# Keys and values of batch 0 of the second context attention are made in the retention

## The chip, the cores and the metric

The kernel runs on one core of a Trainium2 chip. The time is that of the device, in microseconds, from one launch of the whole program; the comparison uses the median of several runs. TensorE (PE in the profile; PEld is its weight load), VectorE (DVE), ScalarE (ACT), GpSimd (POOL) and SyncE (SP) run side by side, each in the order of its own program, and wait for one another on semaphores.

## The reference, cut to what matters

The model is a chain of six residual blocks on a stream x of 8 batches x 64 tokens x 256 features; the context `ctx_1024` has 8 batches x 256 tokens x 256 features.

```python
x = x + _L0_xattn_ref(_layernorm(x), ctx_1024, ...)            # first context attention
x = x + _L0_attn_ref(_layernorm(x), Wq, Wk, Wv, Wg, Wo, gn)    # retention
x = x + _L0_ffn_ref(_layernorm(x), W1, b1, W2, b2, ...)        # two experts with perturbed weights
x = x + _L1_xattn_ref(_layernorm(x), ctx_1024, ctx_1024, mask, Wq, bq, Wk, bk, Wv, bv, Wo, bo)
x = x + _L1_attn_ref(_layernorm(x), ...)                       # causal self-attention
x = x + _L1_ffn_ref(_layernorm(x), ...)                        # eight experts, two per token
```

Two blocks matter here. The retention ends, for each token, in an output of 512 values that is scaled by its root mean square and by a gate, and then multiplied by `Wo` (`o = rmsnorm(o, gn) * silu(x @ Wg)`, `return o @ Wo`). The second context attention (`_L1_xattn_ref`) has 16 heads of 16 features; its keys and values, `ctx_1024 @ Wk + bk` and `ctx_1024 @ Wv + bv`, depend on the context and the weights alone and not on x.

## The kernel before

All data are float32. The 512 tokens are 4 tiles of 128 (two halves of two tiles). One function per engine (`@block.tensor`, `@block.scalar`, ...) lists that engine's work by hand, and this list is the order in which the engine does it. A step has a name, such as `("dK", 3)`: the letter is the block (a first context attention, b retention, c its feed-forward, d second context attention), the rest the step and its index.

PSUM has 8 banks. `job_order()` lists all steps that fill a bank, in TensorE's order; the n-th step gets bank n mod 8. `claim` makes TensorE wait until the step 8 places earlier has been read out of its bank. `finished` makes an engine wait until a step's product is there, `written` until its copy out of the bank is done.

The names at the two places of the change:

- Retention. `retention_turned(t)` transposes the gated output of tile t (L807, step `bOT`); it waits for `b_gated`, which DVE's `gated(t)` (L1831, L1832) raises. ACT copies the result in `turned_b(t)` (L1233). `retention_projected(h)` multiplies two tiles by `Wo` (L552, step `bwo`) and waits for both copies. Before it stands a `search()` step (a bisection for a weight threshold that goes on over the whole first half of the kernel: DVE compares, L1562, TensorE counts with matmuls of one column, L573, and adds, L579). After it come the counting matmuls of the next search step, the transposes of the feed-forward's input (`cT`, L533) and its first products (`c1`, L542).
- Second context attention. A batch b needs keys `dK` (L542 on `CTX,RA`, copied with the bias into `KT` by ACT at L1096) and values `dV` (L589, copied into `VB` by ACT at L1093). `KT` and `VB` have two places each, b mod 2. The input is transposed (`dT`, L533), the queries are made (`dq`, L542 on `FT,RA`), and then `second_attention()` runs over i: scores of batch i in two pairs (`dS`, L697), the transposed probabilities of batch i-1 (`dPT`, L623), the product with the values of batch i-2 (`dO`, L711). DVE masks the scores and takes their maximum (`masked`, L1690, L1695), ACT takes exponentials and sums (L1124), DVE inverts the sums (L1703), POOL scales most of the probabilities (L2151) and ACT the rest (L1156), TensorE transposes them, and DVE copies that (L1710).

The weights `xk_w` and `xv_w` are loaded in the region `RA` once the step `("af2", 0, 1)` of the first block is done, far ahead of both places.

Of the kernel before, what the change touches and what calls it, by code (L numbers as in the profile page):

```python
# [84 lines left out]
def job_order():  # L85

    H = range(NH)
    out = []
# [89 lines left out]
    retained(3)  # L178
    out.append(("bwo", 0))
    search()  # L180
    out.extend([("bOT", 2), ("bOT", 3), ("bwo", 1)])
    search()
    out.extend([("cT", 0), ("c1", 0, 0, 0), ("c1", 0, 0, 1)])
    search()
# [13 lines left out]
    out.append(("c2", 0, 1))  # L198
    search(3)
    out.extend([("c1", 1, h, f) for h in H for f in range(4)])  # L200
    out.extend([("c2", 1, 0), ("c2", 1, 1), ("dT", 0), ("dq", 0), ("dK", 0), ("dT", 1), ("dq", 1)])
    for i in range(NB + 2):
        for s in (0, 2):
            if 0 < i <= NB:
                out.extend([("dPT", i - 1, s), ("dPT", i - 1, s + 1)])
            if i < NB:
                out.extend([("dS", i, s), ("dS", i, s + 1)])
            if s == 0 and i + 1 < NB:
                out.append(("dK", i + 1))
            if s == 0 and i > 1:  # L210
                out.append(("dO", i - 2))
            if s == 2 and i < NB:
                out.append(("dV", i))
    out.extend([("dmo", h) for h in H])
    def project(n, h, chunks):
# [52 lines left out]
def _build(nc, A, out, ctx):  # L268
# [252 lines left out]
    def _(pe):  # L521
        parts = [0]

        def loaded(*names):
            for n in names:
                pe.wait_ge(S("ld_" + n), 16)
# [152 lines left out]
        def second_attention():  # L679

            def turned_pair(b, s0):
                for s in (s0, s0 + 1):
                    pe.wait_ge(S("d_scaled"), 4 * b + s + 1)
                    if s > s0:
                        pe.wait_ge(S("d_scaled_act"), 2 * b + s // 2 + 1)
                    turned_probs(("dPT", b, s), PR[:, s, :])

            def scores_pair(b, s0):
                if s0 == 0:
                    pe.wait_ge(S("d_qd_ready"), b + 1)  # L690
                    written(pe, ("dK", b))
                for s in (s0, s0 + 1):
                    claim(pe, ("dS", b, s))
                for c in range(2):
                    for s in (s0, s0 + 1):
                        at = slice(32 * s, 32 * s + 32)
                        ins = pe.matmul(bank(("dS", b, s))[:, c * SK:(c + 1) * SK], QP[at, b % 2, c, :, :],  # L697
                                        KT[at, b % 2, c, :], start=True, stop=True)
                        if c:
                            ins.then_inc(filled(("dS", b, s)), 1)  # L700

            def pv(b):
                for s in range(4):
                    written(pe, ("dPT", b, s))
                written(pe, ("dV", b))
                ps = claim(pe, ("dO", b))
                for c in range(2):
                    for kc in range(2):
                        for s in range(4):
                            j = 4 * c + s  # L710
                            ins = pe.matmul(ps[32 * s:32 * s + 32, c * P:(c + 1) * P],  # L711
                                            VB[:, b % 2, kc, 32 * j:32 * j + 32],
                                            d_turned[b % 2][:, s, c * 256 + kc * P:c * 256 + (kc + 1) * P],
                                            start=(kc == 0), stop=(kc == 1))
                ins.then_inc(filled(("dO", b)), 1)

            for i in range(NB + 2):
                for s0 in (0, 2):
                    if 0 < i <= NB:
                        turned_pair(i - 1, s0)  # L720
                    if i < NB:
                        scores_pair(i, s0)
                    if s0 == 0 and i + 1 < NB:
                        keys("d", d_wk, i + 1)
                    if s0 == 0 and i > 1:
                        pv(i - 2)
                    if s0 == 2 and i < NB:
                        values("d", d_wv, i)

        loaded("ident", "v_w")  # L730
# [126 lines left out]
        loaded("ro_w")  # L857
        retention_projected(0)
        search()
        retention_turned(2)  # L860
        retention_turned(3)
        retention_projected(1)
        search()
# [26 lines left out]
        for h in range(NH):  # L890
            ffn_out("c1", "c2", 1, h, 4, c_hid[1], c_w2[1])

        loaded("xq_w", "xk_w", "xv_w")
        for h in range(NH):
            pe.wait_ge(S("d_z"), h + 1)
            to_fm("dT", h, Z)
            written(pe, ("dT", h))
            fm(("dq", h), d_wq, 0, FT, half[h])
            if h == 0:
                keys("d", d_wk, 0)  # L900
        second_attention()
        loaded("xo_w")
        for h in range(NH):
# [166 lines left out]
    def _(act):  # L1070
# [88 lines left out]
        def second_attention():  # L1159
            for b in range(NB):  # L1160
                for s in range(4):
# [2 lines left out]
                        act.wait_ge(S("d_rinv"), 4 * (b - 1))  # L1164
                    exponentials(b, 4, s, PR[:, s, :], s).then_inc(S("d_p"), 1)
                    if s == 1:
                        if b + 1 < NB:
                            keys("d", "xk_b", b + 1)
                        scale_last(b, 1)
                    if s == 3:  # L1170
                        values_of("d", b)
                        scale_last(b, 3)

        TABLE = "natural_log_exp_and_others"
# [86 lines left out]
        outputs_b(3)  # L1261
        norm(0)
        root(3)
        turned_b(2)
        turned_b(3)
        search()
        norm(0)
# [36 lines left out]
        norm(0)  # L1304
        norm(1)
        copy_fm(("dT", 0), FT[:, :, half[0]])
        keys("d", "xk_b", 0)
        copy_fm(("dT", 1), FT[:, :, half[1]])
        second_attention()

# [973 lines left out]
```

## Time and profile before

| what | us |
|---|---|
| median of 3 runs | 601.94 |
| lowest, highest | 601.48, 602.63 |
| the profiled execution: its own time | 601.87 |
| the profiled execution: its span | 600.1 |
| PE busy in the span | 533.2 (89%) |
| DVE busy | 429.9 (72%) |
| ACT busy | 288.3 (48%) |
| POOL busy | 113.8 (19%) |
| mean granted clock of TensorE | 0.934 of full speed |

The profiled execution takes 1.77 us outside its span, and is 0.07 us under the median. All positions in time below are microseconds from the start of the span. The granted clock has two levels in this trace, 1.00 (2.4 GHz) and 0.50 (1.2 GHz). The busy time of TensorE is not its work at full speed: at the lower level the same matmuls are busy for nearly twice as long, so a gap filled and a clock kept are read from the window table, not from the busy share.

### The profile page before, as it was taken

How to read it: one execution, taken by the hardware profiler on the slowest of the kernel's cores; microseconds unless marked ns; L12 is line 12 of the kernel's file. 1: busy time of each engine (PE TensorE's matmuls, PEld its weight loads, DVE VectorE, ACT ScalarE, POOL GpSimd, SP SyncE). 2: the span in 40 equal slices, each digit the busy share in tenths (PEclk: the TensorE clock that was granted, in tenths of full speed). 3: DMA queues.
4: the chain of work that ended last, by engine and by line, in shares of the span. 5: the costliest groups of instructions: out<-in, count | busy, mean ns of one | idle time of the engine just before them, and what ended most of it. 6: DMA issues, size and time to landing. Idle time of an engine off the chain costs nothing.

```text
span 600.1 us, 12479 instructions
## 1 busy us (share of the span) xinstructions
PE 533.2 (89%) x4922; PEld 452.6 (75%) x4922; DVE 429.9 (72%) x1184; ACT 288.3 (48%) x587; POOL 113.8 (19%) x130
## 2 busy tenths in 40 slices
PE   5789999789899986999898898887899968999997
PEld 4678888678775865788686676665789968989987
DVE  3787788768885567565795588887698885786463
ACT  3246666532425864573340566664225312975550
POOL 0225543320010000000000476876000000000000
PEclk9969999779898987888998999998899989999999
DMA  8940000000020000300003600000020002223001
GB/s 286 414 171 3 1 2 3 3 0 1 2 71 1 2 2 0 91 2 2 2 1 151 269 2 1 2 1 2 1 72 2 2 2 71 71 75 135 1 2 37
DMA packets 8394, 29.35 MB, mean 49 GB/s; under 512 B 1808, under 2 KB 3472, under 8 KB 6032
## 3 DMA queue, kind: packets, MB, share of 16 engines
q1 hardware_dynamic: 8336, 28.55, 13.1%
q8 instruction: 40, 0.66, 0.5%
q14 instruction: 18, 0.15, 0.1%
HBM read 28.02 MB, written 0.52 MB: 48 GB/s over the span
## 4 chain that ended last, share of the span: by engine, by line
PE 63%; DVE 24%; ACT 7%; issue 5%; POOL 0%; DMA 0%; SPq 0%; DVEq 0%; ACTq 0%
PE psum L561 22%; PE psum L542 13%; PE psum L603 7%; DVE PR L1690 4%; DVE RC L1562 4%; PE psum L573 4%; PE psum L552 3%; PE psum L589 2%; PE psum L650 2%; ACT PR L1124 2%; PE psum L636 2%; PE psum L772 1%; ACT RC L1104 1%; DVE FT L1630 1%; PE psum L533 1%
## 5 line engine op out<-in xcount | busy, mean ns | idle before, releaser
L1104 ACT ACTIVATE RC<-BIG,nbias 128x2048 bf16<-128x2048 uint16 x31 | 62.0, 2000 | 31.6 <-DVE nbias L1510 28.0
L1562 DVE TENSOR_SCALAR RC<-BIG,cand 128x2048 bf16<-128x2048 uint16 x93 | 67.1, 777 | 0.0
L573 PEld LDWEIGHTS psum<-onesb,RC 128*128 128x128 bf16 x1488 | 43.4, 97 | 17.0 <-issue 9.8
L573 PE MATMUL psum<-onesb,RC 128*128 128x1 bf16 x1488 | 45.3, 164 | 8.5 <-DVE RC L1562 6.9
L2151 POOL TENSOR_SCALAR PR<-PR,rinv 128x256 f32<-128x256 f32 x48 | 45.5, 962 | 25.7 <-DVE rinv L1703 25.7
L1124 ACT ACTIVATE PR<-PR,nmx 128x256 f32<-128x256 f32 x64 | 32.0, 500 | 31.7 <-DVE nmx L1695 31.6
L2123 POOL TENSOR_SCALAR PR<-PR,rinv 128x256 f32<-128x256 f32 x32 | 32.6, 1030 | 50.4 <-DVE rinv L1652 50.4
L542 PE MATMUL psum<-FT,RA 128*128 128x256 f32 x112 | 32.2, 447 | 5.7 <-ACT FT L1093 5.7
L542 PE MATMUL psum<-CTX,RA 128*128 128x256 f32 x128 | 33.8, 410 | 2.0 <-DVE PT L1710 1.0
L542 PE MATMUL psum<-FT,RC 128*128 128x256 f32 x128 | 31.6, 401 | 3.6 <-DVE RC L1603 2.2
L1086 ACT ACTIVATE lnv<-mv,eps 128x2 f32<-128x2 f32 x20 | 5.9, 294 | 57.4 <-DVE mv L1415 57.4
L542 PEld LDWEIGHTS psum<-FT,RA 128*128 128x128 f32 x112 | 24.3, 225 | 11.0 <-ACT FT L1093 7.2
L603 PE MATMUL psum<-RC,BIG 128*128 128x256 f32 x128 | 32.1, 406 | 0.0
L589 PE MATMUL psum<-RA,CTX 128*128 128x256 f32 x128 | 31.3, 387 | 0.2 <-DVE PT L1710 0.2
L542 PEld LDWEIGHTS psum<-FT,RC 128*128 128x128 f32 x128 | 24.5, 198 | 8.7 <-DVE RC L1603 3.6
L542 PEld LDWEIGHTS psum<-CTX,RA 128*128 128x128 f32 x128 | 24.8, 203 | 7.8 <-DVE PT L1710 2.2
L623 PE MATMUL psum<-ident,PR 128*128 128x128 f32 x192 | 29.3, 287 | 1.4 <-POOL PR L2151 1.4
L561 PE MATMUL psum<-RB_r,BIG_r 128*128 128x256 f32 x160 | 26.4, 298 | 3.9 <-DVE BIG_r L1998 3.9
L623 PEld LDWEIGHTS psum<-ident,PR 128*128 128x128 f32 x192 | 23.3, 147 | 7.0 <-POOL PR L2151 4.4
L589 PEld LDWEIGHTS psum<-RA,CTX 128*128 128x128 f32 x128 | 24.0, 192 | 6.0 <-issue 2.0
L1690 DVE CUSTOM_DVE_ANT_0 PR<-psum,RB,rany 128x256 f32<-128x256 f32 x64 | 28.1, 476 | 0.3 <-PE psum L697 0.3
L2142 POOL TENSOR_TENSOR KQV<-FV,hmask 128x128 f32<-128x128 f32 x16 | 6.0, 401 | 117.2 <-DVE FV L1765 117.2
(276 smaller groups left out, 1315.3 us busy)
## 6 DMA issues: line engine op xcount, KB each, us to landing
RA<-in_fw SPq DMA_DIRECT2D x8, 1024.0 KB, 4.7
RC<-in_ffn_w SPq DMA_DIRECT2D x2, 1024.0 KB, 11.3
RA<-in_lin_w SPq DMA_DIRECT2D x2, 1024.0 KB, 18.1
CTX<-in_ctx SPq DMA_DIRECT2D x1, 1792.0 KB, 15.9
rows<-in_rows SPq DMA_DIRECT2D x1, 1674.0 KB, 6.9
RB<-in_mask SPq DMA_DIRECT2D x2, 512.0 KB, 6.4
RC<-in_eq_w SPq DMA_DIRECT2D x1, 1024.0 KB, 4.7
RC<-in_ek_w SPq DMA_DIRECT2D x1, 1024.0 KB, 6.9
```

What stands on the lines that cost most here:

```text
L542: ins = pe.matmul(ps[:, c, :], w[:, k, (c0 + c) * P:(c0 + c + 1) * P], src[:, k, tok], start=(k == 0), stop=(k == 1))
L561: ins = pe.matmul(dst, lhs(a), rhs(b), start=(first and n == 0), stop=(last and n == 2))
L573: ins = pe.matmul(ps[:, q:q + 1], smask[:, q, i * P:(i + 1) * P], onesb[:], start=(i == 0), stop=(i == 15))
L589: ins = pe.matmul(ps[:, kt, :], CTX[:, k, at:at + P], wv[:, k, :], start=(k == 0), stop=(k == 1))
L603: ins = pe.matmul(ps[:, j, :], hid[:, k, at:at + P], w2[:, k, :], start=(k == 0), stop=(k == 2 * n_f - 1))
L623: ins = pe.transpose(ps[:, i * P:(i + 1) * P], src[:, i * P:(i + 1) * P], ident[:])
L1104: act.activation(smask[:, 0, :], KEY[:, 0, :], ACT.Sign, bias=nbias[:], accum_out=signs[:])\
L1124: ins = act.activation(PR[:, r, pr * 256:(pr + 1) * 256], src[:, pr * 256:(pr + 1) * 256], ACT.Exp, bias=nmx[:, b % 2, j:j + 1], accum_out ...
L1562: dve.tensor_scalar(smask[:, q, :], key(q, phase), cand[:, q:q + 1], None, ALU.is_lt)\
L1690: ins = dve.tensor_tensor_reduce(PR[:, s, pr * 256:(pr + 1) * 256], ps[:, pr, :], d_mask[:, b, :], rany[:, b:b + 1], -3.0e38, ALU.add, ALU ...
L2123: ins = pool.tensor_scalar(at, at, rinv[:, b % 2, 2 * s + pr:2 * s + pr + 1], None, ALU.mult)
L2151: ins = pool.tensor_scalar(at, at, rinv[:, b % 2, 2 * s + pr:2 * s + pr + 1], None, ALU.mult)
```

## The change

`keys("d", ..., 0)` and `values("d", ..., 0)` move out of the second attention into the end of the retention: on TensorE the keys stand ahead of `retention_turned(2)` and the values between `retention_turned(2)` and `retention_turned(3)`; on ACT their copies stand ahead of `turned_b(2)` and `turned_b(3)`. Where the keys of batch 0 stood (between the queries of the two halves) stand those of batch 1, and the loop of the second attention makes nothing for batches 0 and 1 but the values of batch 1. The wait for the loads of `xk_w` and `xv_w` moves with the keys. `job_order()` is changed alike, so the steps between the two places use other banks.

```diff
@@ job_order
-    out.extend([("bOT", 2), ("bOT", 3), ("bwo", 1)])
+    out.extend([("dK", 0), ("bOT", 2), ("dV", 0), ("bOT", 3), ("bwo", 1)])
...
-    out.extend([("c2", 1, 0), ("c2", 1, 1), ("dT", 0), ("dq", 0), ("dK", 0), ("dT", 1), ("dq", 1)])
+    out.extend([("c2", 1, 0), ("c2", 1, 1), ("dT", 0), ("dq", 0), ("dK", 1), ("dT", 1), ("dq", 1)])
@@ second_attention, TensorE (the list of job_order is changed in the same way)
-                    if s0 == 0 and i + 1 < NB:
+                    if s0 == 0 and 0 < i < NB - 1:
                         keys("d", d_wk, i + 1)
                     if s0 == 0 and i > 1:
                         pv(i - 2)
-                    if s0 == 2 and i < NB:
+                    if s0 == 2 and 0 < i < NB:
                         values("d", d_wv, i)
@@ the end of the retention, TensorE
         search()
+        loaded("xk_w", "xv_w")
+        keys("d", d_wk, 0)
         retention_turned(2)
+        values("d", d_wv, 0)
         retention_turned(3)
         retention_projected(1)
@@ ahead of the second attention, TensorE
-        loaded("xq_w", "xk_w", "xv_w")
+        loaded("xq_w")
...
             if h == 0:
-                keys("d", d_wk, 0)
+                keys("d", d_wk, 1)
@@ second_attention, ACT
-                        if b + 1 < NB:
+                        if 0 < b < NB - 1:
                             keys("d", "xk_b", b + 1)
...
-                        values_of("d", b)
+                        if b > 0:
+                            values_of("d", b)
@@ the end of the retention, ACT
         root(3)
+        keys("d", "xk_b", 0)
         turned_b(2)
+        values_of("d", 0)
         turned_b(3)
@@ ahead of the second attention, ACT
-        keys("d", "xk_b", 0)
+        keys("d", "xk_b", 1)
```

TensorE at the end of the retention. `CTX,RA` are the keys, `RA,CTX` the values, `ident,RA` the turned outputs, `RB,RA` the product with `Wo`. Before:

```order
L552 MATMUL psum<-RB,RA 128x256 x8
L579 MATMUL psum<-cnt,onesf 128x8
L807 MATMUL psum<-ident,RA 128x128 x8
L552 MATMUL psum<-RB,RA 128x256 x8
L573 MATMUL psum<-onesb,RC 128x1 x48
```

and now:

```order
L552 MATMUL psum<-RB,RA 128x256 x8
L579 MATMUL psum<-cnt,onesf 128x8
L542 MATMUL psum<-CTX,RA 128x256 x4
L807 MATMUL psum<-ident,RA 128x128 x4
L589 MATMUL psum<-RA,CTX 128x256 x4
L807 MATMUL psum<-ident,RA 128x128 x4
L552 MATMUL psum<-RB,RA 128x256 x8
L573 MATMUL psum<-onesb,RC 128x1 x48
```

The turned outputs of tiles 2 and 3, which stood side by side, now have four matmuls ahead of each.

ACT at the same place (`ms` is the root of the mean square, `KQV` holds `KT` and `VB`, `RA<-psum` is the turned output, `RC,signs` a search step). Before:

```order
L1228 ACTIVATE ms<-ms,eps 128x4
L1229 ACTIVATE ms<-ms 128x4
L1233 ACTIVATE RA<-psum,cols 128x4x128 x2
L1104 ACTIVATE RC,signs<-BIG,nbias 128x2048
```

and now (the lines have moved by 3 or 4):

```order
L1232 ACTIVATE ms<-ms,eps 128x4
L1233 ACTIVATE ms<-ms 128x4
L1099 ACTIVATE KQV<-psum,cols 128x256 x2
L1237 ACTIVATE RA<-psum,cols 128x4x128
L1096 ACTIVATE KQV<-psum 128x512
L1237 ACTIVATE RA<-psum,cols 128x4x128
L1107 ACTIVATE RC,signs<-BIG,nbias 128x2048
```

Two copies of the keys and one of the values stand between the roots and the copies of the turned outputs.

TensorE at the start of the second attention (`FT,RA` queries, `KQV` scores, `ident,PR` transposed probabilities). Before:

```order
L533 MATMUL psum<-ident,Z 128x128 x4
L542 MATMUL psum<-FT,RA 128x256 x4
L697 MATMUL psum<-KQV 128x256 x4
L542 MATMUL psum<-CTX,RA 128x256 x4
L697 MATMUL psum<-KQV 128x256 x4
L589 MATMUL psum<-RA,CTX 128x256 x4
L623 MATMUL psum<-ident,PR 128x128 x8
L697 MATMUL psum<-KQV 128x256 x4
```

and now:

```order
L533 MATMUL psum<-ident,Z 128x128 x4
L542 MATMUL psum<-FT,RA 128x256 x4
L697 MATMUL psum<-KQV 128x256 x8
L623 MATMUL psum<-ident,PR 128x128 x8
L697 MATMUL psum<-KQV 128x256 x4
```

The keys and the values between the two pairs of scores and the first transposed probabilities are gone; the keys ahead of the second half's transposes are still there, as those of batch 1.

## Rows read from the trace of the kernel before

**Rows 1.** The page's chain that ended last: shares of the span by engine.

```profile
PE 63%; DVE 24%; ACT 7%; issue 5%; POOL 0%; DMA 0%; SPq 0%; DVEq 0%; ACTq 0%
```

**Rows 2.** The chain in order of time, end of the retention: start, us, what.

```profile
232.86 6.24 PE psum L552 x16
```

**Rows 3.** Timeline, PE, same stretch: start, us, line, form, count, [idle before <-releaser].

```profile
222.38 3.72 PE L552 MATMUL psum<-RB,RA 128*128 128x256 f32 x16
...
226.73 0.63 PE L807 MATMUL psum<-ident,RA 128*128 128x128 f32 x4 [0.52 <-DVE RA L1832]
231.06 0.97 PE L807 MATMUL psum<-ident,RA 128*128 128x128 f32 x4 [3.69 <-DVE RA L1832]
```

**Rows 4.** Timeline, ACT, same stretch.

```profile
229.19 0.20 ACT L1229 ACTIVATE ms<-ms 128x4 f32<-128x4 f32 x1
229.41 0.69 ACT L1233 ACTIVATE RA<-psum,cols 128x512 f32<-128x512 f32 x1
232.07 0.69 ACT L1233 ACTIVATE RA<-psum,cols 128x512 f32<-128x512 f32 x1 [1.97 <-PE psum L807]
```

**Rows 5.** Timeline, DVE, same stretch.

```profile
239.14 0.69 DVE L1836 TENSOR_TENSOR X<-X,psum 128x512 f32<-128x512 f32 x1 [1.97 <-PE psum L552]
```

**Rows 6.** Windows: stretch, length, busy (x) PE, PEld, DVE, ACT, POOL; PEclk, DMA, GB/s.

```profile
227.40:231.06 3.66, 0.00 (x1) 0.03 (x1) 3.53 (x11) 1.69 (x5) 0.00 (x0) 1.00 0.00 0
...
232.86:238.00 5.14, 5.14 (x12) 4.15 (x13) 3.60 (x12) 2.32 (x4) 0.00 (x0) 0.50 0.00 0
```

**Rows 7.** Windows, same columns: idle stretches of PE elsewhere and what followed.

```profile
323.60:326.10 2.50, 0.00 (x0) 0.00 (x0) 1.83 (x8) 0.96 (x3) 0.00 (x0) 1.00 0.75 236
...
326.90:330.10 3.20, 3.20 (x9) 2.49 (x9) 0.64 (x2) 0.00 (x0) 0.00 (x0) 0.50 1.00 417
330.30:331.60 1.30, 1.30 (x8) 1.10 (x8) 0.04 (x1) 0.00 (x0) 1.18 (x4) 1.00 1.01 429
...
411.70:414.10 2.40, 0.00 (x0) 0.00 (x0) 2.09 (x8) 1.88 (x8) 0.81 (x1) 1.00 0.00 0
415.60:422.20 6.60, 5.49 (x44) 3.98 (x43) 3.23 (x9) 0.00 (x0) 1.65 (x2) 0.50 0.00 0
...
292.40:294.00 1.60, 0.00 (x0) 0.00 (x0) 1.53 (x4) 0.00 (x0) 0.00 (x0) 1.00 0.00 0
294.10:299.00 4.90, 4.38 (x18) 3.31 (x19) 4.66 (x11) 1.24 (x4) 0.00 (x0) 1.00 0.02 5
```

**Rows 8.** Timeline, PE, start of the second attention.

```profile
334.93 1.13 PE L697 MATMUL psum<-KQV 32*128 32x256 f32 x8
335.99 1.99 PE L542 MATMUL psum<-CTX,RA 128*128 128x256 f32 x8
...
338.98 1.99 PE L589 MATMUL psum<-RA,CTX 128*128 128x256 f32 x8
341.48 0.66 PE L623 MATMUL psum<-ident,PR 128*128 128x128 f32 x4 [0.51 <-POOL PR L2151]
342.39 0.66 PE L623 MATMUL psum<-ident,PR 128*128 128x128 f32 x4 [0.25 <-POOL PR L2151]
```

**Rows 9.** The chain in order of time, same stretch.

```profile
339.60 2.74 POOL PR L2151 x3
...
344.14 0.48 DVE PR L1690
```

**Rows 10.** Timeline, ACT, same stretch.

```profile
340.21 0.81 ACT L1096 ACTIVATE KQV<-psum,cols 128x256 f32<-128x256 f32 x2
...
343.54 0.57 ACT L1093 ACTIVATE KQV<-psum 128x512 f32<-128x512 f32 x1
```

**Rows 11.** Timeline, DVE, same stretch.

```profile
348.38 0.48 DVE L1690 CUSTOM_DVE_ANT_0 PR<-psum,RB,rany 128x256 f32<-128x256 f32 x1
```

**Rows 12.** Timeline, PE, the same product at either level of the clock.

```profile
414.19 1.08 PE L711 MATMUL psum<-PT,KQV 128*32 128x128 f32 x32 [2.52 <-DVE PT L1710]
...
418.28 1.94 PE L711 MATMUL psum<-BIG,KQV 128*32 128x128 f32 x32 [1.09 <-DVE BIG L1710]
```

More of the change, by code:

```diff
@@ L207, in job_order @@
                 out.extend([("dS", i, s), ("dS", i, s + 1)])
-            if s == 0 and i + 1 < NB:
+            if s == 0 and 0 < i < NB - 1:
                 out.append(("dK", i + 1))
@@ L211, in job_order @@
                 out.append(("dO", i - 2))
-            if s == 2 and i < NB:
+            if s == 2 and 0 < i < NB:
                 out.append(("dV", i))
```

## The prediction

> **What bounds the kernel now.** I read the page's chain of work that ended last first: TensorE has 63% of it, DVE 24%, ACT 7% [rows 1]. The share alone says little, since the change takes no work away: 8 matmul records of keys and 8 of values are only done elsewhere. What counts is what ends last at the two places, so I went on with the chain in order of time, the timelines of each engine and the window table with the granted clock.
>
> At the end of the retention TensorE has nothing to do while DVE gates tile 3. It has transposed tile 2 (226.73, 0.63 us) and then sits idle for 3.69 us until DVE's L1832 is done, just ahead of 231.06 [rows 3]. The reader should see in the window table what follows: granted clock 1.00 while TensorE is idle, 0.50 from its return on, until 238.0 [rows 6]. The transposes of tile 3 take 0.97 us there where those of tile 2 took 0.63 [rows 3], and the product with `Wo`, which is 3.72 us for the first half at 1.00 [rows 3], takes 6.24 us and is on the chain with all of it [rows 2]. DVE waits 1.97 us for its end [rows 5], and the counting and the transposes behind it on TensorE start only then.
>
> At the start of the second attention the picture is the reverse. The first transposed probabilities wait for POOL's scaling, which runs from 339.60 to 342.34 in three pieces and is on the chain [rows 9]. TensorE fills the time ahead of that: scores until 336.0, keys of batch 1 until 338.0, scores, values of batch 0 until 340.9, and then idles 0.51 us [rows 8]. None of these fillers is on the chain.
>
> **Retention, what is added.** Keys of batch 0: 8 records, 1.99 us at full clock [rows 8], from about 226.2, behind the last count. The transposes of tile 2 (gated by 226.73) move from 226.73 to about 228.1, their end to 228.7. Values: another 1.99 us [rows 8], until about 230.6. Gated tile 3 comes at about 230.9, and its transposes start at 231.06 as before. So both products lie in the idle 3.69 us [rows 3] and the 0.5 us ahead of it. The cover is thin, 0.4 us; if DVE gave tile 3 earlier, each us would count.
>
> ACT: the roots end at 229.39 [rows 4]. Two copies of the keys, 0.81 us [rows 10], then the copy of tile 2, 0.69 us [rows 4], end at 230.9; the values' copy, 0.57 us [rows 10], at 231.5. Tile 3's transposes now end at 231.06 + 0.63 = 231.7 at the earliest, so its copy is not held up. The first use of tile 2's copy is the product with `Wo`, which needs tile 3's as well. Behind these copies on ACT stand the search's activation, whose reader on DVE stands behind the addition of 239.14 [rows 5], and then a norm that waits for DVE; neither is hurried. The new wait for two weight loads costs nothing, since they were issued at the end of the first block. SP queues the mask behind the end of `bwo`, so this load comes earlier with it, with nobody waiting. The banks: each claim near the new steps reaches back 8 steps, to scores and outputs of tiles 2 and 3 that had been read before their roots were taken; none is late.
>
> **Retention, what is gained.** If TensorE has work from 226.2 to 230.6, I expect the clock to stay at 1.00. Then the transposes of tile 3 save 0.97 - 0.63 = 0.34 us and the product 6.24 - 3.72 = 2.52 us, together **2.86 us** [rows 2, 3]. It now ends at 236.2. DVE cannot use all of this: its work ahead ends at 239.14 - 1.97 = 237.17 [rows 5], so the addition is 1.97 us earlier. But the next item on TensorE is the count and the transposes of the feed-forward's first half, which don't wait for this addition, and then its first products; the search's sum behind these sets what DVE does next. The second half's norm, 1.97 us earlier, is still ready ahead of that sum, since TensorE has 3.7 us of first products in between. So the full 2.86 us are handed on, and from there the chain goes through all engines in turn without a wait for a load. Bounds: the low level lasted some 7 us here; after the idle stretch at 323.6 it was over by 330.3, 4.1 us after the return [rows 7]. Had it been as short here, it had ended near 235.2, and the gain would be 0.34 + (235.2 - 232.86)/2 = 1.5 us. Without any effect of the clock the gain is 0, as the chain through DVE's gate is untouched. I take 2.86, the row of this place.
>
> **Attention, what is removed.** Keys of batch 1 now stand where those of batch 0 stood, between the queries of both halves: TensorE and ACT do the same there, no gain. Keys and values between the scores, 2 x 1.99 us [rows 8], go away, but the transposes behind them wait for POOL, so this is worth 0. On ACT 0.81 + 0.57 us go [rows 10]; the scaling behind them gets 0.2 to 0.7 us earlier, but DVE's masks and POOL's pieces, which go on until 342.34 [rows 9], set the rest: 0.
>
> **Attention, what comes late instead.** TensorE finishes the second pair of scores (1.13 us [rows 8]) at 337.1 and then idles until 341.48, 4.4 us instead of 0.51. In this trace idle stretches of 3.66, 2.50 and 2.40 us were each followed by a granted clock of 0.50; one of 1.60 us was not [rows 6, 7]. So I expect 0.50 here too, and at a place where TensorE is on the chain: POOL's last piece, transposes (342.39, 0.66 us), scores of batch 1, DVE's mask at 344.14 [rows 8, 9]. At the low level the first transposes take 0.97 us (231.06 [rows 3]) and end at 342.45, the second end at 343.4, and the scores take 1.94 us instead of 1.1, by the ratio of L711 at its two levels, 1.94 to 1.08 [rows 12]. They end at 345.3, not 344.1: **+1.2 us**. If the level is low for only 4.1 us after the return, as at 326, it ends at 345.6 and this is all. If it lasts 7 us, as at the retention, to 348.5, the keys of batch 2, the next transposes and scores (4.0 us of work at full clock) are slowed as well: 3.2 us of low level do 1.6 us of it, 2.4 are left, and they end at 350.9. DVE wants them at 348.38 [rows 11]: +2.5 us. If the clock doesn't fall it is 0. I take +1.4 us, near the short case, which the full load on TensorE behind POOL resembles. DVE has no idle stretch long enough behind it to take this back, so it stays to the end.
>
> **The sum.** The profiled execution's own time is 601.87 us. 601.87 - 2.86 + 1.4 = **600.4 us**. The median of the runs, 601.94, is 0.07 above, so no correction.
>
> The Trainium skill, in "TensorE: Matmul & The Clock Gate", Part 1, advises against modelling the ramp: its penalty is under 1% of a typical kernel's span. It is under 1% here too, by rows 2 and 3, but the whole of the sum; whoever follows the advice gets 601.9, which is the second rival below.
>
> **Rivals.** (A) The clock holds at the attention: the gain alone, 601.87 - 2.86 = 599.0 us. For it: the idle stretch of 1.60 us that cost nothing [rows 7]; against: 4.4 us is longer than each one that was followed by 0.50. (B) What is saved is nothing: the clock falls anyway near 231, or the low level moves into the next weak stretch, the count and the wait for ACT's copy right behind the product, and slows the feed-forward's first products instead. Up to 3.4 us of these at half speed cost 1.7 us; with the attention's +1.4 this eats the 2.86 us: 601.6 to 601.9 us. For it: this next stretch is just as thin in work; against: the idle stretch of 1.60 us at 292.4, longer than any in there, stayed at 1.00 [rows 7]. (C) Slower: the idle stretch made at the attention costs the long case, 2.5 us, and the retention gives only its short case, 1.5: 602.9 us. It decides from where the low level at the attention lasts beyond 346 while that at the retention ends before 236.
>
> **How the numbers follow.** A change of under 0.2% (1.2 us) can't be told from none in a measurement of this kernel; below 600.7 is faster, above 603.1 slower. Forecast (clock kept at the retention, lost at the attention): 0.55, with 599.6 to 601.4 as its own range by the bounds of the two terms; about two thirds of it lie under 600.7. Rival A 0.16, B 0.21, C 0.08 (half of it over 603.1). Faster: 0.37 + 0.16 + 0.02 = 0.55; slower 0.05; same 0.40. The range from 598.9 to 601.9 takes in A and nearly all of B and leaves out C and the ends, under 2 in 10.
>
> **What would show it.** In the profile after: keys and values at 226 to 231 on TensorE with an idle stretch of under 1 us ahead of tile 3's transposes; clock 1.00 from 231 to 236 and L552 at 3.7 us, not 6.2; the feed-forward's first product 2.9 us earlier. At the attention, some 3 us earlier than before by then, an idle stretch of 4.4 us on TensorE that ends on POOL, 0.50 behind it, and DVE's mask of batch 1 about 1.2 us later against the start of the attention. I am wrong if L552 still shows 6.2 us, if the stretch behind POOL is at 1.00, or if tile 3's transposes come after 231.2, because ACT or the values held them up.

## The result, and the profile after

| | before | changed |
|---|---|---|
| median of 20 runs | 597.04 us | 600.36 us |
| lowest to highest | 590.28 to 602.63 us | 596.39 to 603.10 us |
| ratio | | 1.0076, interval 1.0046 to 1.0105 |
| profiled execution: own time, span | 601.87, 600.1 us | 600.59, 598.8 us |

The change makes the kernel slower, by 0.5%. The ratio needs one remark: it leaves out executions that lie far above the fastest of their kernel, which here takes out before's upper group at 601 to 603 us and none of the changed kernel's, so I also give means over all executions. They are 598.18 and 599.64 us in these 20 and 20, a difference of 1.5 us, give or take 1.8 (1.96 standard errors), which is not clear of none by itself. Over all that were timed in this study they are 597.05 us for before (131 executions) and 600.11 us for the changed kernel (32): **+3.1 us, give or take 1.0**. Against only the 49 executions of before that ran beside it, it is +2.4 us, give or take 1.3.

The predicted 600.4 us is next to the measured 600.36 by luck: two errors met, the start of the sum was 5 us too high and the change was given the wrong sign.

The chain's shares after, where the page of before has [rows 1]:

```profile
PE 64%; DVE 23%; ACT 6%; issue 5%; DMA 0%; SPq 0%; POOL 0%; DVEq 0%; ACTq 0%
```

They say as little as before. The end of the retention, timeline of PE in the changed kernel, against [rows 3] (start, us, line, form, count, idle before and its releaser):

```profile
224.85 0.28 PE L579 MATMUL psum<-cnt,onesf 128*128 128x8 f32 x2
224.99 1.97 PE L542 MATMUL psum<-CTX,RA 128*128 128x256 f32 x8
226.80 0.60 PE L807 MATMUL psum<-ident,RA 128*128 128x128 f32 x4
227.24 1.89 PE L589 MATMUL psum<-RA,CTX 128*128 128x256 f32 x8
229.98 0.63 PE L807 MATMUL psum<-ident,RA 128*128 128x128 f32 x4 [0.85 <-DVE RA L1838]
231.43 3.69 PE L552 MATMUL psum<-RB,RA 128*128 128x256 f32 x16 [0.82 <-issue]
...
237.48 3.72 PE L542 MATMUL psum<-FT,RC 128*128 128x256 f32 x16 [0.69 <-ACT FT L1096]
```

Keys and values lie in the idle stretch, of which 0.85 us is left, and the product with `Wo` takes 3.69 us where it took 6.24 [rows 2]. ACT, against [rows 4]:

```profile
228.34 0.84 ACT L1099 ACTIVATE KQV<-psum,cols 128x256 f32<-128x256 f32 x2
229.06 0.69 ACT L1237 ACTIVATE RA<-psum,cols 128x512 f32<-128x512 f32 x1
229.63 0.61 ACT L1096 ACTIVATE KQV<-psum 128x512 f32<-128x512 f32 x1
230.64 0.69 ACT L1237 ACTIVATE RA<-psum,cols 128x512 f32<-128x512 f32 x1 [0.41 <-PE psum L807]
```

The moved copies are done 0.41 us before tile 3's transposes are. DVE's addition, which had waited 1.97 us [rows 5], waits for nothing now:

```profile
236.00 0.68 DVE L1842 TENSOR_TENSOR X<-X,psum 128x512 f32<-128x512 f32 x1
```

The start of the second attention, PE's timeline, against [rows 8]:

```profile
330.07 1.16 PE L697 MATMUL psum<-KQV 32*128 32x256 f32 x16
336.62 2.01 PE L623 MATMUL psum<-ident,PR 128*128 128x128 f32 x8 [5.39 <-POOL PR L2157]
338.56 2.08 PE L697 MATMUL psum<-KQV 32*128 32x256 f32 x8
340.57 3.78 PE L542 MATMUL psum<-CTX,RA 128*128 128x256 f32 x8
344.15 1.91 PE L623 MATMUL psum<-ident,PR 128*128 128x128 f32 x8
345.99 1.13 PE L697 MATMUL psum<-KQV 32*128 32x256 f32 x8
```

Both pairs of scores are done in 1.16 us, TensorE is idle for 5.39 us, and everything up to 346.0 takes nearly twice its time (keys 3.78 us, 1.99 in [rows 8]). DVE's masks of batch 1 wait for it; before, they came at 344.14 [rows 9] and 348.38 [rows 11], counted from the trace's start. To compare them I count from DVE's read of the second half's queries, which in the kernel before was

```profile
335.04 0.88 DVE L1765 TENSOR_SCALAR FV<-psum,cols 128x256 f32<-128x256 f32 x2 [4.70 <-PE psum L542]
```

and is now, with the masks of the first and of the second pair of scores behind it:

```profile
330.18 0.88 DVE L1771 TENSOR_SCALAR FV<-psum,cols 128x256 f32<-128x256 f32 x2 [4.86 <-PE psum L542]
...
340.67 0.48 DVE L1696 CUSTOM_DVE_ANT_0 PR<-psum,RB,rany 128x256 f32<-128x256 f32 x1 [1.71 <-PE psum L697]
...
347.15 0.48 DVE L1696 CUSTOM_DVE_ANT_0 PR<-psum,RB,rany 128x256 f32<-128x256 f32 x1 [2.45 <-PE psum L697]
```

The window table of the changed kernel, columns as in [rows 6] (stretch, length, busy of PE, PEld, DVE, ACT, POOL, then PEclk), retention first, has the clock:

```profile
229.90:235.20 5.30, 4.40 (x30) 3.71 (x31) 4.56 (x17) 3.50 (x6) 0.00 (x0) 1.00 0.00 0
...
331.30:335.60 4.30, 0.00 (x0) 0.00 (x0) 3.20 (x14) 2.09 (x8) 0.86 (x1) 1.00 0.78 330
336.60:345.90 9.30, 9.28 (x32) 6.87 (x32) 4.79 (x22) 5.99 (x20) 6.67 (x9) 0.50 0.01 3
346.00:352.00 6.00, 6.00 (x38) 4.71 (x38) 4.27 (x15) 3.06 (x10) 2.24 (x3) 1.00 0.00 0
```

1.00 where before had 0.50, and 0.50 for the 9.3 us behind the new idle stretch.

**Stages.** To compare executions I cut each trace at five events of its timelines: start of DVE's last gating (L1832 before), start of the feed-forward's first product behind it, end of its last product (L603), DVE's first read of the second half's queries (L1765), start of the first weight cast (L1739), end. In us:

| profiled execution | up to gating | retention's end | feed-forward | entry | attention | rest | own time |
|---|---|---|---|---|---|---|---|
| before | 230.2 | 11.2 | 81.6 | 11.9 | 17.4 | 247.7 | 601.9 |
| before, second | 227.2 | 10.2 | 80.5 | 12.0 | 17.4 | 247.7 | 596.7 |
| before, third | 229.8 | 10.2 | 80.5 | 12.0 | 17.4 | 247.7 | 599.3 |
| changed | 229.1 | 8.3 | 80.8 | 11.9 | **20.9** | 247.7 | 600.6 |
| changed, second | 230.4 | 8.3 | 80.8 | 11.9 | **21.0** | 247.8 | 602.0 |

The changed kernel gains 1.9 to 2.9 us at the end of the retention and loses 3.6 at the start of the attention, in each pair. Some expectations below give the attention as 16.95 or 20.5 us: it is the same stretch, counted from the second instruction of the read of the queries, 0.4 us later.

### The profile page after: what moved, and what is told of

The parts are those of the page before. It is cut to its first block, busy times and chain, and to the rows that moved or that the text cites. A ratio compares the mean times of both kernels' runs of the same rounds, so it can differ in the third digit from the quotient of the medians.

```text
span 598.8 us, 12479 instructions
## 1 busy us (share of the span) xinstructions
PE 530.7 (89%) x4922; PEld 451.1 (75%) x4922; DVE 429.6 (72%) x1184; ACT 288.5 (48%) x587; POOL 113.7 (19%) x130
## 4 chain that ended last, share of the span: by engine, by line
PE 64%; DVE 23%; ACT 6%; issue 5%; DMA 0%; SPq 0%; POOL 0%; DVEq 0%; ACTq 0%
PE psum L561 22%; PE psum L542 13%; PE psum L603 7%; PE psum L573 4%; DVE RC L1568 4%; DVE PR L1696 4%; PE psum L552 3%; PE psum L589 2%; PE psum L650 2%; ACT PR L1127 2%; PE psum L636 2%; PE psum L772 1%; PE psum L623 1%; ACT RC L1107 1%; DVE FT L1636 1%
## 5 line engine op out<-in xcount | busy, mean ns | idle before, releaser
L542 PE MATMUL psum<-CTX,RA 128*128 128x256 f32 x128 | 35.6, 427 | 2.0 <-DVE PT L1716 1.0
L623 PE MATMUL psum<-ident,PR 128*128 128x128 f32 x192 | 30.6, 299 | 5.9 <-POOL PR L2157 5.9
L542 PE MATMUL psum<-FT,RC 128*128 128x256 f32 x128 | 30.0, 387 | 3.9 <-DVE RC L1609 2.2
L623 PEld LDWEIGHTS psum<-ident,PR 128*128 128x128 f32 x192 | 24.7, 154 | 11.3 <-POOL PR L2157 8.4
L603 PE MATMUL psum<-RC,BIG 128*128 128x256 f32 x128 | 32.3, 408 | 0.0
L542 PEld LDWEIGHTS psum<-CTX,RA 128*128 128x128 f32 x128 | 26.0, 213 | 8.3 <-DVE PT L1716 1.8
L603 PEld LDWEIGHTS psum<-RC,BIG 128*128 128x128 f32 x128 | 25.5, 204 | 3.5
## 6 DMA issues: line engine op xcount, KB each, us to landing
RC<-in_ffn_w SPq DMA_DIRECT2D x2, 1024.0 KB, 11.2
```

The source lines that it names most:

```text
L542: ins = pe.matmul(ps[:, c, :], w[:, k, (c0 + c) * P:(c0 + c + 1) * P], src[:, k, tok], start=(k == 0), stop=(k == 1))
L603: ins = pe.matmul(ps[:, j, :], hid[:, k, at:at + P], w2[:, k, :], start=(k == 0), stop=(k == 2 * n_f - 1))
L623: ins = pe.transpose(ps[:, i * P:(i + 1) * P], src[:, i * P:(i + 1) * P], ident[:])
```

## The experiments

Each kernel was run beside the kernel before; the means are over all executions, against the mean of 597.05 us of before, with 1.96 standard errors of the difference. Against only those executions of before that ran beside each, the differences are +2.4 (1.3), -1.3 (1.2), -0.7 (1.0), +2.2 (1.7), +4.0 (2.6), -2.5 (1.9), -3.1 (1.7) and -7.4 (2.3), in the order of the table. By these the attention filled is not clear of before; the others are.

| kernel | executions | mean | against before | retention's end | attention |
|---|---|---|---|---|---|
| changed (two labels) | 32 | 600.11 | +3.1 (1.0) | 8.3 | 20.9, 21.0 |
| retention filled (two) | 24 | 595.34 | -1.7 (1.1) | 8.3 | 17.4, 17.3 |
| changed, attention filled (two) | 24 | 596.00 | -1.1 (0.9) | 8.3, 8.4 | 17.4 |
| changed, half filled | 12 | 599.54 | +2.5 (1.3) | 8.3 | 20.9 |
| attention alone | 12 | 600.84 | +3.8 (2.4) | 11.1 | 21.0 |
| keys only | 12 | 594.36 | -2.7 (1.6) | 10.0 | 17.4 |
| keys only, retention filled | 12 | 593.47 | -3.6 (1.6) | 8.3 | 17.4 |
| keys only, three fills | 6 | 589.99 | -7.1 (2.0) | 8.3 | 17.4 |

The theory: TensorE's granted clock decides both places, by the idle stretches that the change closes and opens. "Idle matmuls" are products of the keys' shape, written to a bank that the next step overwrites from its first matmul on.

**The retention alone.** The kernel before with idle matmuls in place of the two moved products, and the wait for the two weights ahead of them:

```diff
 def retention_turned(t):
     ps = claim(pe, ("bOT", t))
+    if t >= 2:
+        idle_products(ps, d_wk, 1)       # 4 matmuls with d_wk and CTX
     pe.wait_ge(S("b_gated"), t + 1)
```

> The kernel before, with 4 idle matmuls (keys' shape, about 2 us, never read) ahead of each of the last two turned outputs of the retention; the attention is as before. Theory 1 (the granted clock decides both places): TensorE has no long idle stretch at the end of the retention, the product with Wo (L552) takes 3.7 us and not 6.2, and the kernel is 2 to 3.5 us faster than before (ratio 0.994 to 0.997). Rival (the clock falls there anyway or elsewhere, the gain of the retention does not exist): ratio 1.000 within 0.001.

Measured: ratio 0.9987 (0.995 to 1.0023), mean 595.09 us. The window table shows 1.00 in the whole stretch where before had 0.50 [rows 6]:

```profile
229.90:236.20 6.30, 4.92 (x50) 4.22 (x51) 5.53 (x19) 3.17 (x5) 0.00 (x0) 1.00 0.00 0
```

> The kernel of e1_ret_fill once more, for the mean of its executions beside before on one chip. Theory 1: retention stage 8.3 us again against 10.2 to 11.3 in before, 1.5 to 3 us faster on the mean. Rival (the gain does not reach the end): the same as before within 0.5 us.

Measured: ratio 1.002 (0.9982 to 1.0057), mean 595.59 us, retention's end 8.3 us again. The ratios are not clear of 1, and that of the first run lies outside the 0.994 to 0.997 that I expected; the two together have a mean of 1.7 us less than before, where I had expected 2 to 3.5 and then 1.5 to 3. So this gain is real at its stage (1.9 to 2.9 us) and on the mean smaller than the 2.86 us of my sum.

**The attention's idle stretch filled.** The changed kernel, and 8 idle matmuls ahead of the first transposed probabilities:

```diff
 def turned_probs(name, src):
     ps = claim(pe, name)
+    if name == ("dPT", 0, 0):
+        idle_products(ps, d_wk, 2)
+        pe.wait_ge(S("d_scaled"), 1)     # moved here from the caller
```

> The changed kernel, with 8 idle matmuls (about 4 us, never read) ahead of the first transposed probabilities of the second attention, in the idle stretch of 5.4 us that the change made there. Theory 1: the clock stays at 1.00 behind POOL's scaling, the stretch from the second half's queries to the first cast of weights takes 17.4 us as before and not 20.9, and the kernel is about 3.6 us faster than the changed one, 2 to 3.5 us faster than before (ratio 0.994 to 0.997). Rival (the loss is not the clock, but the moved banks or the moved copies on ScalarE): as slow as the changed kernel, ratio 1.000 to 1.006.

Measured: ratio 1.0026 (0.9991 to 1.0061), mean 596.29 us, 3.8 us under the changed kernel's. Against before it is 0.8 us (give or take 1.3) and not the 2 to 3.5 us that I expected, and the ratio alone would fit the rival as well; the stage and the distance to the changed kernel decide. PE's timeline and a window:

```profile
331.60 3.72 PE L598 MATMUL psum<-CTX,RA 128*128 128x256 f32 x16
337.06 0.66 PE L634 MATMUL psum<-ident,PR 128*128 128x128 f32 x4 [1.74 <-POOL PR L2169]
```

```profile
337.00:352.00 15.00, 14.46 (x112) 10.70 (x112) 12.45 (x50) 10.09 (x35) 11.39 (x15) 1.00 0.01 2
```

With 1.74 us idle instead of 5.39 the clock holds and the attention stage is 17.4 us, as before. The banks, the copies on ACT and the order of all other steps are those of the changed kernel, so none of them costs these 3.6 us.

> The kernel of e2_att_fill once more (the changed kernel with its idle stretch in the attention filled). Theory 1: attention stage 16.95 us, retention stage 8.3 us, the mean of its executions 1.5 to 3 us under that of before, as e10_ret_fill_again. Rival (something else in the change costs time): 1 us or more above e10_ret_fill_again.

Measured: ratio 1.0024 (0.9991 to 1.0057), mean 595.70 us, 1.4 us under before where I had expected 1.5 to 3, and 0.1 us (give or take 1.6) above the retention alone on the same chip; over both runs of each it is 0.7 us (give or take 1.1) above. These means don't exclude a third cost of 1 us; the stages do, since from the last gating to the end both kernels take 363.5 us in all four traces.

**The attention alone.** The changed kernel without the two products and their copies, in either place (batch 0 uses old contents of `KT` and `VB`):

```diff
-    keys("d", d_wk, 0)
     retention_turned(2)
-    values("d", d_wv, 0)
     retention_turned(3)
```

> The changed kernel without keys and values of batch 0, neither in the retention nor in the attention (batch 0 uses what stands in their place): the removal from the attention alone, and the retention's idle stretch as before. Theory 1: the loss alone, 2.5 to 4 us slower than before (ratio 1.004 to 1.007), although it does 4 us less of TensorE's work. Rival (the removed work was on the path, the loss comes from the retention): not slower, ratio 0.995 to 1.000.

Measured: ratio 1.0048 (1.0004 to 1.0091), mean 600.84 us. The retention's end is at 11.1 us, as in the first trace of before, and the attention at 21.0, as in the changed kernel. PE's timeline has the same idle stretch and the same slow work behind it:

```profile
336.08 2.02 PE L623 MATMUL psum<-ident,PR 128*128 128x128 f32 x8 [5.40 <-POOL PR L2154]
```

A kernel that does 4 us of matmul work less than before is 3.8 us slower on the mean (give or take 2.4). Its one trace shows the loss at the attention only: its feed-forward (79.4 us) and entry (10.3 us) are shorter than in before, and its whole span of 598.3 us lies among those of before, 594.9 to 600.1.

**Half the fill.** As the filled attention, with 4 idle matmuls.

> The changed kernel with 4 idle matmuls (2 us) in the attention's idle stretch of 5.4 us, half as many as in e2_att_fill; 3.4 us stay idle. If the loss grows with the idle stretch in proportion: attention stage 18.5 to 19 us, 1.5 to 2 us of the 3.6 lost. If the granted clock falls or not, and the rest follows from that: it either falls (stage 19 to 20.6 us) or it doesn't (16.95 us).

Measured: ratio 1.0063 (1.0027 to 1.0098), mean 599.54 us. Timeline and windows:

```profile
331.58 1.99 PE L598 MATMUL psum<-CTX,RA 128*128 128x256 f32 x8
337.05 2.01 PE L634 MATMUL psum<-ident,PR 128*128 128x128 f32 x8 [3.47 <-POOL PR L2169]
```

```profile
337.00:346.00 9.00, 8.95 (x31) 6.78 (x32) 4.83 (x22) 5.86 (x20) 6.38 (x9) 0.50 0.01 3
```

The attention stage is 20.9 us. An idle stretch of 3.47 us costs the same 3.6 us as one of 5.39, and 1.74 us cost nothing. It is all or nothing here: the reading by proportion (18.5 to 19 us) fell. That is this place; no length of idle stretch follows from it for others (see Open).

**Before and after once more.** Unchanged kernels, for other executions' profiles.

> The kernel before, unchanged, for another profiled execution and its spread. If the profiled execution of before was a slow one among its kind (its 601.87 us stand against a mean of about 597 in later runs), the low level behind the retention's idle stretch will be shorter here than the 6.8 us of that trace, and the time from the last gating on DVE to the feed-forward's first product shorter than 11.24 us. If that trace was typical, it is 11.2 us again.

> The kernel before, unchanged, a third profiled execution. Theory 1: the stages with a full TensorE take the same time as in the other two; what differs are the stages with a low level of the clock (retention stage 10.2 to 11.3 us, attention 16.95 us, and the part ahead of the retention).

> The changed kernel, unchanged, beside before on the same chip. Theory 1 (loss of 3.6 to 4 us in the attention, gain of about 1.8 us in the retention on the mean of executions): 1.5 to 2.5 us slower than before (ratio 1.0025 to 1.004), attention stage from the second half's queries to the first cast 20.5 us again. Rival (loss and gain cancel, as in the two profiled executions after their common start): ratio 1.000 within 0.001.

Measured for before: ratios 0.9887 (0.9834 to 0.994, 6 executions) and 0.9996 (0.9954 to 1.0037, 12 executions) against itself. The first interval leaves out 1 although the kernel is the same: it shows how far six executions of this kernel can lie from its others, and is why I read means of many and stages. The retention's end is 10.2 us in both. PE's timeline and windows of the second execution:

```profile
227.99 1.09 PE L807 MATMUL psum<-ident,RA 128*128 128x128 f32 x4 [3.71 <-DVE RA L1832]
229.90 5.11 PE L552 MATMUL psum<-RB,RA 128*128 128x256 f32 x16 [0.82 <-issue]
```

```profile
229.90:232.70 2.80, 2.80 (x7) 2.24 (x8) 2.10 (x9) 2.27 (x4) 0.00 (x0) 0.50 0.00 0
232.90:235.00 2.10, 2.10 (x17) 1.77 (x16) 1.22 (x3) 0.00 (x0) 0.00 (x0) 1.00 0.00 0
```

Here the low level was over by 232.9, inside the product, which took 5.11 us instead of 6.24. The trace that I had started from was the dearer case. For the changed kernel: ratio 1.0045 (1.001 to 1.008), mean 600.90 us, the attention at 21.0 us again; slower by 3.9 us (give or take 1.5), more than the 1.5 to 2.5 us I had expected.

**A version that keeps the gain.** The keys of batch 0 stood between the queries of the two halves, with TensorE's 8 records and ACT's two copies on the chain. This kernel moves them alone; keys of batch 1 and values of batch 0 stay where POOL is waited for:

```diff
-    out.extend([("bOT", 2), ("bOT", 3), ("bwo", 1)])
+    out.extend([("bOT", 2), ("dK", 0), ("bOT", 3), ("bwo", 1)])
...
-    ... ("dT", 0), ("dq", 0), ("dK", 0), ("dT", 1), ("dq", 1)])
+    ... ("dT", 0), ("dq", 0), ("dT", 1), ("dq", 1)])
```

> The kernel before with one step moved: keys of batch 0 go from between the two halves' queries to between the last two turned outputs of the retention. Keys of batch 1 and values of batch 0 stay in the attention's first iteration, where POOL's scaling is waited for. Theory 1: no new idle stretch in the attention; the keys' 2 to 2.5 us and ScalarE's 0.8 us leave the path between the halves (about 2 to 3 us gained), and half of the retention's idle stretch is filled (0 to 2.9 us gained): 2 to 5.5 us faster than before (ratio 0.991 to 0.997). Rival (the time between the halves is not on the path): 0 to 2.9 us, ratio 0.995 to 1.000.

Measured: ratio 0.9976 (0.9936 to 1.0016), mean 594.36 us. The entry is 9.9 us, not 11.9; the attention stays at 17.4. In PE's timeline the retention's idle stretch is 1.97 us and the clock falls all the same:

```profile
230.23 0.63 PE L807 MATMUL psum<-ident,RA 128*128 128x128 f32 x4 [1.97 <-DVE RA L1832]
231.68 5.30 PE L552 MATMUL psum<-RB,RA 128*128 128x256 f32 x16 [0.82 <-issue]
```

The windows around it, of the same run:

```profile
229.00:230.20 1.20, 0.00 (x0) 0.00 (x1) 1.13 (x4) 1.01 (x3) 0.00 (x0) 1.00 0.00 0
231.70:235.00 3.30, 3.30 (x8) 2.67 (x9) 2.63 (x11) 2.36 (x4) 0.00 (x0) 0.51 0.00 0
```

The rival, that the time between the halves is not on the path, fell with the entry's 2.1 us; the mean alone, 2.7 us (give or take 1.6) less than before, fits the rival's 0 to 2.9 us too.

> The kernel of e4_keys_only with 4 idle matmuls ahead of the turned output of tile 2, and no others: the retention's idle stretch is filled as in the changed kernel, the second attention's entry and end are as in e4_keys_only. Theory 1: retention stage 8.3 us (9.96 in e4_keys_only), entry of the attention 10.3 us, attention 16.95 us; about 4 us faster than before (ratio 0.993), so that 3 to 4 us of what e9_keys_fills gained come from its fills at the queries and at the last product. Rival (e9's gain is that of the retention's fill): within 1 us of e9_keys_fills (ratio 0.988).

Measured: ratio 0.9983 (0.9945 to 1.0021), mean 593.47 us; retention's end 8.3 us, attention 17.3, as expected; the entry is 9.6 us where I expected 10.3; the mean gained 3.6 us.

The last version adds idle matmuls in two more places, ahead of the first half's queries and ahead of the product with the values of the last batch but one:

```diff
     to_fm("dT", h, Z)
+    if h == 0:
+        loaded("xk_w")
+        idle_products(claim(pe, ("dq", 0)), d_wk, 1)
     written(pe, ("dT", h))
...
 def pv(b):
+    if b == NB - 2:
+        idle_products(claim(pe, ("dO", b)), d_wk, 1)
```

> The kernel of e4_keys_only (keys of batch 0 in the retention, all else of the attention as before) with 4 idle matmuls each at three more idle stretches of TensorE: ahead of the turned output of tile 2, ahead of the first half's queries of the second attention (idle 2.65 us there), and ahead of the product with the values of the last batch but one (idle 2.5 us). Theory 1: the clock stays at 1.00 at all three: the queries take 2.0 us and not 3.1 to 3.2, the product with Wo 3.7; 5 to 8 us faster than before (ratio 0.987 to 0.992). Rival (the clock falls all the same): as e4_keys_only, ratio about 0.996.

Measured: ratio 0.9876 (0.9837 to 0.9916), mean 589.99 us in 6 executions; all six, 586.4 to 592.1, lie under before's mean, while the six of the unchanged kernel that gave nearly the same ratio went from 589.7 to 601.2. PE's timeline at the retention, and then at the queries:

```profile
227.04 3.69 PE L552 MATMUL psum<-RB,RA 128*128 128x256 f32 x16 [0.83 <-issue]
```

```profile
314.09 1.89 PE L598 MATMUL psum<-CTX,RA 128*128 128x256 f32 x8
316.91 1.99 PE L542 MATMUL psum<-FT,RA 128*128 128x256 f32 x8 [0.92 <-ACT FT L1109]
```

In the kernel with the keys moved only, the queries were

```profile
323.07 3.20 PE L542 MATMUL psum<-FT,RA 128*128 128x256 f32 x8 [2.65 <-ACT FT L1093]
```

The queries take 1.99 us where they took 3.20, and the entry is 8.2 us. At the end of the attention the fill stands ahead of L721; without it (second line, the version with the retention's fill only) the same product took 1.56 us behind an idle stretch of 2.68:

```profile
401.17 1.08 PE L721 MATMUL psum<-PT,KQV 128*32 128x128 f32 x32 [0.81 <-DVE PT L1726]
407.40 1.56 PE L719 MATMUL psum<-PT,KQV 128*32 128x128 f32 x32 [2.68 <-DVE PT L1721]
```

The product with the output weights behind it takes 3.72 us in both.

This version beats both kernels. It computes the same as before, with 24 more records of matmuls than before that nobody reads. Its mean is 3.5 us (give or take 2.4) under the version with the retention's fill only, on another chip and from six executions. That the two further fills give this much is not shown: from the last gating to the end the two traces take 359.9 and 360.5 us, the entry is 1.4 us shorter and the rest 0.8 longer, and the other 4.7 us between them lie ahead of the gating (224.8 against 229.4), where the code is the same. Against before the stages behind the gating bear the gain out: 359.9 against 367.7 to 369.9 us.

## Why the prediction was wrong

**What held.** Both products lie in the retention's idle stretch, ACT's copies are hidden, the wait for the weights costs nothing, L552 falls to 3.7 us, and the clock holds there. In the attention the removed work was worth nothing, TensorE idles until POOL is done, and the clock falls behind it. The mechanisms of both terms, the clock kept here and lost there, were the right ones; the size of the loss was not, and with it the sign of the whole.

**The step that failed: "I take +1.4 us, near the short case", with +2.5 us as its upper bound.** It is 3.6 us (20.9 against 17.4 us), in all three traces with this idle stretch and in the one with 3.47 us. Two parts of it:

- "The level is low for only 4.1 us after the return", or at most 7: it was low for 9.3 us of full work on TensorE (336.6 to 345.9). The working for the long case was sound as far as it went: the first mask is 1.39 us later against the queries' read (340.67 - 330.18 against 344.14 - 335.04), +1.2 in the prediction. But the keys, transposes and scores behind it then all run at 0.50, and the mask of the second pair of scores is 3.6 us later (347.15 - 330.18 against 348.38 - 335.04). With 9.3 us in place of 7, that working gives 2.5 + 2.3/2 = 3.65 us. I had taken the span of a low level from two other places as its limit, and of two values the one near the low end without a row for it. They were no bound: the trace of before has a longer low level, 10.1 us with TensorE busy for 10.02 of them, behind the idle stretch from 28.4 to 31.2:

```profile
28.40:31.20 2.80, 0.00 (x0) 0.00 (x0) 2.64 (x14) 1.32 (x1) 1.77 (x3) 1.00 1.00 382
33.30:43.40 10.10, 10.02 (x69) 7.84 (x70) 9.66 (x29) 4.18 (x11) 2.60 (x2) 0.50 0.35 123
```

With this row as the dear case the working would have given 2.5 + 3.1/2 = 4.05 us at most, more than the 2.86 us gained, and the sign would have been open.
- "Finishes the second pair of scores at 337.1 and then idles 4.4 us": the stretch is 5.39 us. The two pairs, set side by side, use different rows of the array and run together, 16 records in 1.16 us. That alone changed nothing: 3.47 us idle cost the same.

**The gain, 2.86 us,** was that of the profiled execution (11.2 to 8.3), and 1.9 in the two others; the retention filled alone gives 1.7 us on the mean. The prediction's bounds, 1.5 to 2.86, held it, but its value was the upper end. The gain was read from the one trace that was the dearest of three.

**The start of the sum.** Three runs of 601.5 to 602.6 us and one trace looked like a kernel with a spread of 0.2%. Its executions go from 589.3 to 602.6 us. The spread goes with the granted clock: of the 111 executions of before that were timed beside the experiments, the 14 with a mean clock of 0.953 took 589.3 to 592.2 us and the 23 with 0.934 took 600.6 to 602.4. The Trainium skill, in "TensorE: Matmul & The Clock Gate", Part 1, says that the slow matmuls at a kernel's start differ from run to run, because the clock's control does not start with the kernel; by the stage table, stretches that the change doesn't touch differ by up to 3 us between executions (up to the gating: 227.2 to 230.4 us). No run here shows whether that begins at the kernel's start. With before at 597.05 the same working would have given 595.6, and with the measured terms, -1.7 and +3.6, 599.0; measured are 600.1.

**The rivals.** C, the slower side, had the right mechanism in the attention: the long low level there against a short one in the retention. It was given 0.08 because its prices, 2.5 and 1.5 us, kept it at +1. With 3.6 and 1.9 it is the case that happened. A is refuted by the window table. B is refuted by the stages: the gain at the retention's end is there, and the feed-forward behind it, 80.8 us, has not taken it back (81.6 and 80.5 in before); the filled retention, 1.7 us faster on the mean, agrees.

**The remark on the ramp.** The sentence of the Trainium skill that the prediction cites is on the slow matmuls at a kernel's start. The low levels at stake here follow waits in its middle, and the 2.86 us of rows 2 and 3 are the cost of one of them. With a mean granted clock of 0.934 the low level fills some 79 of the 600.1 us of span (an estimate, 2 x 0.066 x 600.1).

**Open.** The mean of the changed kernel is 1.2 us (give or take 1.2) above what the retention alone (-1.7, by the filled kernels' mean) and the attention's stage (+3.6) add up to. The rest behind the cast is 247.7 us in before, changed and half filled, and 245.1 in the retention filled and in the attention filled, whose code there is the same. The same wait behaves in two ways there. In before an idle stretch of 2.52 us ahead of 414.19 [rows 12] is followed by 0.50 (415.6 to 422.2 [rows 7]); with the retention filled the level stays at 1.00 behind it:

```profile
409.79 1.08 PE L719 MATMUL psum<-PT,KQV 128*32 128x128 f32 x32 [2.52 <-DVE PT L1721]
```

```profile
409.80:412.30 2.50, 2.28 (x40) 1.64 (x40) 2.30 (x7) 0.91 (x3) 2.50 (x4) 1.00 0.00 0
```

And in before the level was low for 9.7 us from 265.3 on, where TensorE had no idle stretch longer than the 0.97 us just ahead of it in the 15 us before:

```profile
265.66 0.60 PE L552 MATMUL psum<-Wr,FV 128*128 128x8 f32 x2 [0.97 <-ACT FV L1093]
```

```profile
265.30:275.00 9.70, 9.34 (x76) 8.54 (x77) 3.76 (x18) 2.90 (x5) 0.00 (x0) 0.50 0.01 2
```

So the length of an idle stretch does not decide alone, the 1.60 us at 292.4, which the prediction set against rival B, are no bound, and a change also moves what later stretches cost. By the traces from the last gating on, the filled kernels are 4 to 6 us faster than before (363.5 against 367.7 to 369.9 us) where their means are 1.7 and 1.1 us lower; how much of a mean comes from such later stretches, these runs don't tell. Nor is it shown why the low level lasts 9 us at full load here and 4 us behind 326.

## What to carry to other kernels

Work that an engine does while it waits is not free to move: price the idle stretch that it leaves, not only the one that it fills. On TensorE look up what is at 1.00 only because a filler stands there, and if the consumer behind is on the chain, take as the dear case the longest low level in the whole trace, not that of the nearest place. And before a sum of two terms of 1 to 3 us is made, ask how one execution differs from the next: a median of three and one trace may all come from one group.

## What the hardware showed that I had not expected

- Idle stretches of 5.39 and 3.47 us cost the same (3.6 us), 1.74 us in the same place cost nothing; 1.97 us at the end of the retention did bring the low level, 0.85 us did not. At the attention's end 2.52 us were followed by 0.50 in before and by 1.00 with the retention filled.
- Four score products on different 32-row strips ran as one: 16 records in 1.16 us, 8 in 1.13 us. The Trainium skill, in "TensorEngine Tiling (Array Packing)", Key Properties, says that tiles of the array work independently of one another; the trace agrees.
- The same program took between 589.3 and 602.6 us, a spread of 2.2%, with mean granted clocks of 0.953 at the one end and 0.934 at the other.
